# The router's ranking of the tokens moved into the mixture-of-depths block of a six-layer decoder kernel

## What was changed

`rank_block` is gone, and `depths_block` does its work beside the network. GpSimd has no work left in it. The normalised tiles (`xn`) and the outputs (`y`) are kept whole, 64 tiles each. Scores come from one VectorE operation per tile that subtracts the mean, multiplies by the router's vector and sums the row into `dot` (`accum_out`); a single small operation scales them by the deviation. The five comparisons stand on VectorE between the evacuations (`kept`) of outputs. The sum `x + xn` is made on ScalarE, in place in `g.x`, from step 5 on (`twice`). The products by the weights (`final`) run once the weights are there, two chunks per step until they have caught up, and each chunk is stored after that. `p_t` has one buffer in place of two (`p_r` takes the bank). The loops of `sweep` in this block are written out. `ROWS_AT` is 5, `TURN_AT` 9 and `TWICE_AT` 5; `turn(n)` transposes chunk n once the copy of chunk n-1 is made, and `outputs(j)` waits, as before, for the evacuation of chunk j-2, which is `kept(j - 2)`.

```diff
@@ TensorE @@
+                turn(0)
+                for k in range(CHUNKS):
+                    if k + 1 < CHUNKS:
+                        turn(k + 1)
+                    if k == ROWS_AT:
+                        pe.wait_ge(S["score"], 1)
...
+                        last.then_inc(S["rows_done"], 1)
+                    if k == TURN_AT:
+                        pe.wait_ge(S["weights"], 1)
...
+                        last.then_inc(S["turned"], 1)
+                    pe.wait_ge(S["xt"], k + 1)
+                    for f in range(NF):
+                        need(pe, S["gelu"], (k - 1) * NF + f + 1)
+                        mm(p_h[:, f, :], w1[:, f * PARTS:(f + 1) * PARTS], xt[:, k % 2, :],
+                           start=True, stop=True).then_inc(S["hidden"], 1)
+                    if k > 0:
+                        outputs(k - 1)
+                outputs(CHUNKS - 1)
@@ ScalarE, after the four GELUs of step k @@
+                    if k == ROWS_AT:
+                        act.wait_ge(S["rows"], 1)
+                        A(sig[:], rows[:], ACT.Sigmoid).then_inc(S["sig"], 1)
+                    for c in (2 * (k - TWICE_AT), 2 * (k - TWICE_AT) + 1):
+                        if inside(c, CHUNKS):
...
+                                last = A(g.x[:, t, :], g.x[:, t, :], ACT.Identity,
+                                         scale=raised[:, t:t + 1], bias=offset[:, t:t + 1])
+                            last.then_inc(S["twice"], 1)
@@ VectorE @@
+                def dotted(first, end):
+                    for t in range(first, end):
+                        need(dve, S["dot"], t - 1)
+                        v.scalar_tensor_tensor(dots[:, t % 2, :], g.x[:, t, :], g.mean[:, t:t + 1],
+                                               wrt[:], ALU.subtract, ALU.mult,
+                                               accum_out=dot[:, t:t + 1]).then_inc(S["dot"], 1)
...
+                dve.wait_ge(S["router_in"], 16)
+                dve.wait_ge(S["weights_in"], 16 * len(loads))
+                dotted(0, TILES // 2)
+                for k in range(4, 8):
+                    normed(k)
+                kept(0)
+                dotted(TILES // 2, TILES)
+                dve.wait_ge(S["dot"], TILES)
+                v.tensor_tensor(score[:], dot[:], g.rstd[:], ALU.mult).then_inc(S["score"], 1)
+                kept(1)
+                for k in range(8, CHUNKS):
+                    normed(k)
+                kept(2)
+                kept(3)
...
+                for j in range(8, CHUNKS):
+                    for _ in range(2):
+                        if done < j - 1:
+                            final(done)
+                            done += 1
+                    kept(j)
+                for j in range(done, CHUNKS):
+                    final(j)
@@ program @@
-            g.weight = m.sb("weight", [PARTS, TILES])
             norm_block(nc, g, "norm5")
-            rank_block(nc, g, io)
             depths_block(nc, g, io, out)
```

More of the change, by code:

```diff
@@ L1344, in _ @@
                             v.bn_stats(g.stat[:, t, :], g.x[:, t, :]).then_inc(S["stats"], 1)
[L1349 to L1448, removed]
@@ L1479, in _ @@
                     sp.dma_start(to[:], io[name]).then_inc(S["weights_in"], 16)
[L1481 to L1487, removed]
+                sp.dma_start(wrt[:], io["mod_wr"]).then_inc(S["router_in"], 16)
+                sp.dma_start(tri[:], io["earlier"]).then_inc(S["order_in"], 16)
+                for k in range(CHUNKS):
+                    sp.wait_ge(S["res"], k + 1)
+                    sp.dma_start(out[:, tiles(k), :], y[:, tiles(k), :]).then_inc(S["stored"], 16)
+                sp.wait_ge(S["stored"], 16 * CHUNKS)
             @block.tensor
@@ L1520, in _, with turn @@
-                sweep(pe, CHUNKS, 1, 1, step)
+                def turn(n):
+                    pe.wait_ge(S["xn"], PER_CHUNK * (n + 1))
+                    need(pe, S["xt"], n)
+                    for u in range(PER_CHUNK):
+                        last = nc.tensor.transpose(p_t[:, u * D:(u + 1) * D],
+                                                   xn[:, n * PER_CHUNK + u, :],
+                                                   g.const[:, C_ID:C_ID + 128])
+                    last.then_inc(S["transposed"], 1)
@@ new lines, in outputs @@
+                def outputs(j):
+                    pe.wait_ge(S["gelu"], (j + 1) * NF)
+                    need(pe, S["kept"], j - 1)
+                    for u in range(PER_CHUNK):
+                        for f in range(NF):
+                            last = mm(p_y[:, j % 2, u * D:(u + 1) * D],
+                                      gel[:, j % 2, f, u * D:(u + 1) * D], w2[:, f, :],
+                                      start=(f == 0), stop=(f == NF - 1))
+                    last.then_inc(S["out"], 1)
@@ L1522, in _ @@
+                outputs(CHUNKS - 1)
             @block.scalar
             def _(act):
+                A = nc.scalar.activation
                 act.wait_ge(S["weights_in"], 16 * len(loads))
[L1526 to L1538 removed]
@@ L1539, in _, with keep @@
-                sweep(act, CHUNKS, 1, 0, step)
-            @block.gpsimd
-            def _(pool):
-                def step(k, par):
-                    need(pool, S["xn"], PER_CHUNK * (k + 1))
-                    need(pool, S["res"], k - 1)
-                    nc.gpsimd.tensor_tensor(
-                        tiles(xs[:, par, :]), g.x[:, bass.ts(k, PER_CHUNK), :],
-                        tiles(xn[:, par, :]), ALU.add).then_inc(S["sum"], 1)
-                sweep(pool, CHUNKS, 0, 0, step)
+                def keep(n):
+                    act.wait_ge(S["transposed"], n + 1)
+                    need(act, S["hidden"], NF * (n - 1))
+                    nc.scalar.copy(xt[:, n % 2, :], p_t[:]).then_inc(S["xt"], 1)
@@ new lines, in kept, with final @@
+                def kept(j):
+                    dve.wait_ge(S["out"], j + 1)
+                    v.tensor_tensor(y[:, tiles(j), :],
+                                    p_y[:, j % 2, :].rearrange("p (u d) -> p u d", d=D),
+                                    bc(b2[:].rearrange("p (o d) -> p o d", o=1),
+                                       PARTS, PER_CHUNK, D), ALU.add).then_inc(S["kept"], 1)
+                def final(j):
+                    dve.wait_ge(S["twice"], j + 1)
+                    dve.wait_ge(S["kept"], j + 1)
+                    for t in range(j * PER_CHUNK, (j + 1) * PER_CHUNK):
+                        last = v.scalar_tensor_tensor(y[:, t, :], y[:, t, :], weight[:, t:t + 1],
+                                                      g.x[:, t, :], ALU.mult, ALU.add)
+                    last.then_inc(S["res"], 1)
@@ new lines, in _ @@
+                own = bc(rows[:].rearrange("p (s o) -> p s o", o=1), PARTS, SEQ, SEQ)
+                others = bc(rows[:].rearrange("p (o s) -> p o s", o=1), PARTS, SEQ, SEQ)
+                v.tensor_tensor(ahead[:], others, own, ALU.is_gt).then_inc(S["step"], 1)
+                kept(4)
+                v.tensor_tensor(same[:], others, own, ALU.is_equal).then_inc(S["step"], 1)
+                dve.wait_ge(S["step"], 2)
+                dve.wait_ge(S["order_in"], 16)
+                kept(5)
@@ new lines, in _ @@
+                v.tensor_tensor(same[:], same[:], tri[:], ALU.mult).then_inc(S["step"], 1)
+                dve.wait_ge(S["step"], 3)
+                v.tensor_tensor(ahead[:], ahead[:], same[:], ALU.add).then_inc(S["step"], 1)
+                dve.wait_ge(S["step"], 4)
+                kept(6)
+                v.tensor_reduce(rank[:], ahead[:], AX.X, ALU.add).then_inc(S["step"], 1)
+                dve.wait_ge(S["step"], 5)
+                dve.wait_ge(S["sig"], 1)
+                v.scalar_tensor_tensor(wgt[:], rank[:], float(KEPT), sig[:], ALU.is_lt, ALU.mult
+                                       ).then_inc(S["weights"], 1)
@@ new lines, in _ @@
+                kept(7)
+                dve.wait_ge(S["turned"], 1)
+                v.tensor_copy(weight[:], p_r[:, SEQ:SEQ + TILES]).then_inc(S["weight"], 1)
+                dve.wait_ge(S["weight"], 1)
+                done = 0
+                for j in range(8, CHUNKS):
[6 more added lines that the diff above has]
+                    final(j)
```

126 lines of the change are left out of this document (56 added, 70 removed).

## The program it belongs to

```python
x = x + _L1_ffn_ref(_layernorm(x, axis=-1), ...)

def _L1_ffn_ref(hidden_states, w_router, W1, b1, W2, b2):
    k = int(S * 0.5)
    scores = jnp.einsum('bsd,d->bs', hidden_states, w_router)
    top_scores, top_idx = jax.lax.top_k(scores, k)
    weights = jax.nn.sigmoid(top_scores)
    selected = jnp.take_along_axis(hidden_states, top_idx[:, :, None], axis=1)
    h = jax.nn.gelu(jnp.einsum('bkd,df->bkf', selected, W1) + b1)
    processed = jnp.einsum('bkf,fd->bkd', h, W2) + b2
    output = hidden_states with weights * processed added at top_idx
```

## The kernel as it stood

| | us |
|---|---|
| median of 3 runs (lowest to highest) | 2147.39 (2143.17 to 2152.14) |
| the profiled execution | 2135.67 |
| its span, first to last instruction | 2133.9 |
| `rank_block`, first DMA issue to that of `depths_block` | 1932.38 to 1999.99 |
| `depths_block` to the end of the span | 1999.99 to 2133.9 |

### Its profile

The page is one execution under the profiler, slowest core; times in us unless marked ns, Lnnn a source line. Parts: engine busy times, 40 slices in busy tenths (PEclk is TensorE's granted clock), DMA queues, the critical chain, the costliest instruction groups (busy, mean ns, idle before and its releaser), DMA issues. The chain is left out here.

```text
span 2133.9 us, 47985 instructions
## 1 busy us (share of the span) xinstructions
PE 1775.2 (83%) x17794; PEld 1342.2 (63%) x17794; DVE 1174.5 (55%) x3134; ACT 1052.3 (49%) x1738; POOL 334.6 (16%) x344
## 2 busy tenths in 40 slices
PE   5878588882599779999999995999978888890499
PEld 2678476661477567777777774677654677670276
DVE  5323499984577614444444443777754555557633
ACT  4522466651588514444544442777746555550243
POOL 0000122220255400000000001011100333333011
PEclk9999799995799959999999996999999899995699
DMA  2399766543111200000000000000002111111001
GB/s 89 85 239 244 194 164 177 159 116 128 44 30 28 73 26 1 1 0 0 0 0 0 0 1 15 1 1 1 1 14 73 58 51 50 49 41 41 16 35 40
DMA packets 114465, 121.97 MB, mean 57 GB/s; under 512 B 15016, under 2 KB 103600, under 8 KB 111280
## 3 DMA queue, kind: packets, MB, share of 16 engines
q1 hardware_dynamic: 114352, 120.42, 20.0%
HBM read 68.47 MB, written 37.75 MB: 50 GB/s over the span
## 5 line engine op out<-in xcount | busy, mean ns | idle before, releaser
L959 DVE SCALAR_TENSOR_TENSOR g_x<-moe_p_y,moe_cw,g_x 128x128 f32 (+1 forms) x512 | 144.2, 345 | 265.6 <-PE moe_p_y L854 256.0
L595 DVE TRANSPOSE_TENSOR_REDUCE core_top<-core_p_s 128x32 bf16<-128x1024 f32 x192 | 239.7, 1248 | 79.0 <-PE core_p_s L717 76.6
L854 PEld LDWEIGHTS moe_p_y<-moe_w,moe_act_t 128*128 128x128 f32 x2048 | 247.5, 192 | 54.1 <-issue 53.7
L912 ACT ACTIVATE moe_act_t<-moe_p_h,moe_b 128x512 f32<-128x512 f32 x256 | 174.3, 687 | 208.5 <-PE moe_p_h L846 205.3
L642 ACT ACTIVATE core_prob<-core_p_s 128x1024 f32<-128x1024 f32 x192 | 196.8, 1025 | 160.6 <-PE core_p_s L687 158.2
L734 PE MATMUL core_p_o<-core_vb,core_prob 128*64 128x36 f32 x6144 | 221.1, 229 | 61.7 <-DVE core_on L628 60.6
L548 POOL TENSOR_TENSOR core_spread<-core_top,g_delta 128x512 bf16<-128x512 bf16 x192 | 200.2, 1043 | 430.2 <-DVE core_top L608 382.4
L734 PEld LDWEIGHTS core_p_o<-core_vb,core_prob 128*64 128x64 f32 x6144 | 200.7, 140 | 89.4 <-issue 63.7
L717 PEld LDWEIGHTS core_p_s<-core_qm,core_kst 64*128 64x128 f32 x3072 | 191.6, 192 | 94.4 <-issue 67.0
L717 PE MATMUL core_p_s<-core_qm,core_kst 64*128 64x128 f32 x3072 | 228.3, 290 | 26.3 <-ACT core_qm L660 26.3
L854 PE MATMUL moe_p_y<-moe_w,moe_act_t 128*128 128x128 f32 x2048 | 249.2, 275 | 0.0
(11 more groups left out here) (184 smaller groups left out, 2519.3 us busy)
## 6 DMA issues: line engine op xcount, KB each, us to landing
bias_scratch<-bias_keep SPq DMA_DIRECT2D x64, 512.0 KB, 7.4
core_bt<-bias_scratch SPq DMA_DIRECT2D x32, 1024.0 KB, 6.0
core_vb<-attn_v SPq DMA_DIRECT2D x384, 36.0 KB, 1.9
core_mt<-in_mask SPq DMA_DIRECT2D x64, 128.0 KB
g_x<-in_x SPq DMA_DIRECT2D x8, 512.0 KB, 7.0
attn_kt<-in_ctx_t SPq DMA_DIRECT2D x4, 1024.0 KB, 7.9
proj_ctx<-in_ctx_t SPq DMA_DIRECT2D x64, 64.0 KB
proj_ctx<-in_ctx_t SPq DMA_DIRECT2D x16, 256.0 KB, 2.6
```

The lines of the kernel that those rows point to most:

```text
L595: v.tensor_reduce(top[:, par, :], p_s[:, slot, :, :].rearrange("p g (n c) -> p (g n) c", c=32), AX.X, ALU.max, apply_transpose=True).then_ ...
L854: last = mm(p_y[:, e % 2, u, :], act_t[:, e % 2, hb, u * D:(u + 1) * D], w3[:, e, hb, :], start=(hb == 0), stop=(hb == 1))
L912: nc.scalar.activation(act_t[:, e % 2, hb, :], p_h[:, e % 2, hb, :], ACT.Silu, bias=b12[:, 2 * e + hb:2 * e + hb + 1]).then_inc(s_a, 1)
L959: last = v.scalar_tensor_tensor(xt_, p_y[:, e % 2, u, :], cw[:, par, u, e:e + 1], xt_, ALU.mult, ALU.add)
```

## On the chip

Faster: a run takes 3.4% less time than it did.

| | us |
|---|---|
| before, median of 4 runs (lowest to highest) | 2145.28 (2140.46 to 2152.14) |
| changed, median of 4 runs | 2077.2 |
| changed, the runs compared | 2065.23, 2074.16, 2080.25 |
| ratio changed to before, 95% interval | 0.9664 (0.9636 to 0.9693) |
| the changed kernel's profiled execution, its span | 2080.25, 2078.0 |

One run of the changed kernel took 2222.32 us at a granted clock of 0.812 and is left out of the ratio. The middle of the other three, 2074.16, lies 0.8 us under the range that was predicted (2075 to 2092), and 6.3 us under the forecast of 2080.5. By the ratio the kernel is 72 us faster (66 to 78), where 66.9 was the sum.

What follows compares the result with a forecast made beforehand. Ranking was taken as serial VectorE work ahead of a TensorE-bound network. Terms -67.6 - 1.3 + 0.7 + 0 + 0.2 + 1.1 = -66.9 took the median 2147.4 to 2080.5 us; own range 2075 to 2087, 8-in-10 range 2075 to 2092.

Steps and rivals of the forecast that it cites:

- The mechanism: Whole change: the ranking, serial time in front, fits into VectorE's free time (over half) during the TensorE-bound network.
- The ranking block: Block ahead of the depths block, first issue 1932.38 to 1999.99, is removed: -67.6 us.
- The start: Start of the depths block: normalising no longer waits for the weights, hidden features from 7.5 us: -1.3, or 0.
- The two turns: Added on TensorE: two turns of the table at 0.35 us each, +0.7 (0.5 to 1.0).
- The scores: VectorE, first half: p = 0.43 us per scoring operation, evacuations 1 and 2 just in time, +0.
- The rival by which two SBUF sources halve this form: VectorE's scores, first half: too slow, TensorE waits for evacuations 1 and 2; +8.2 at p = 0.56, 2088.7; chance 0.20.
- The wait for the weights: VectorE, second half: weights ready at 73.6 us, TensorE asks at 73.65, a tie; +0.2 (0 to 0.5).
- The end: Behind the last evacuation: products of two chunks remain in place of one, 4 x 0.265 = +1.1 us.
- The sum: All terms, whole kernel: -67.6 - 1.3 + 0.7 + 0 + 0.2 + 1.1 = -66.9 us.
- Its own signs: Changed profile: depths block some 67 us earlier, about as long; TensorE unbroken at 1.00; `mod_wgt` waits of tenths.
- Rival (b): Ranking not hidden: all five comparisons on TensorE's path, 22.3 us, 2103; a wait over 2 us before the second turn; chance 0.04.
- Rival (c): Network rounds: waits for evacuations in every round drop TensorE's clock to 1.2 GHz, +112 us, 2192; chance 0.02.

Runs made afterwards that it cites:

- the second profile: The changed kernel, unchanged, profiled and timed again in more rounds: depths block 132.8 us, ratio to the kernel before 0.9677 (0.9655 to 0.9700).

## Afterwards

### Why the prediction was right, and where it failed

**The mechanism** was right: the ranking left the path, the network's stretch stayed TensorE-bound, and no wait took the ranking's place.

**The ranking block**, -67.6: as read. Two profiles of it agree to 0.1 us (67.6 and 67.7), and it is gone.

**The start**, -1.3: hidden features at t = 7.46 (7.5 predicted) in place of 8.81, so -1.35. Behind it the hidden features of chunk 0 took 5.66 (5.77 before), and 4.40 in the second profile; that term, up to -1.4, was not in the sum.

**The two turns**, +0.7: +0.9. The turn itself cost 0.27, less than taken, and each also cost 0.19 in the next matmuls.

**The scores**, p = 0.43 and +0: p = 0.273 and +0. The sum did not change, since everything up to 0.43 was covered; the margin was 10 us and not nil (64 x 0.157). The rival by which two SBUF sources halve this form did not come: its plain form reads 0.348 with two and 0.345 with one, and the scores, with two SBUF sources and a row sum, 0.35. The Trainium skill's "Vector Engine (DVE) Microarchitecture Reference" (Points that are easy to get wrong) states the halving; the rows here differ, and they decide. So the price of a score was too high by 0.157 us, and the sum came out only because the schedule covered either price.

**The wait for the weights**, +0.2: 0, with 0.4 us to spare. The reading that the chain from evacuation 5 and two rounds of TensorE tie was right to 0.4 us, and asking one step earlier did cost the 7.1 that follow from it, and 2.8 more.

**The end**, +1.1: 2.18 - 1.14 = +1.04. From VectorE's last row to the end of the span 2.4 us now, 2.6 before.

**The sum**, -66.9: -67.5 in the traces. So the terms were off by 0.6 together.

**What failed is the lower end of the range.** The step was "Its unknown terms give -67.3 to -65; the runs before spread by -4.2 and +4.8 around their median, so I put its own range at 2075 to 2087". Two things were too small in it. The terms reach -68.8, as the chunk-0 matmuls showed. And the spread of three runs was taken for that of any set, though the prediction itself names a fourth execution, the profiled one, 11.7 us under their median: with it the low end would have been 2147.4 - 67.3 - 11.7 = 2068. Of the 6.3 us between the forecast and the middle run, 0.6 are the terms of the sum, and 2.1 are the base: a fourth run of the kernel before (2140.46) took its median from 2147.39 to 2145.28. The 3.6 that are left lie within the scatter: the layers ahead vary by 17 us, the kernel before differed from itself by 3.4 us in 12 against 17 runs, and the three runs compared stand in the order of their mean granted clocks (2080.25 us at 0.924, 2074.16 at 0.929, 2065.23 at 0.932). What moves that clock stays open.

**Its own signs.** Hidden features from t = 7.5, TensorE unbroken at 1.00 from about t = 13 and no wait of it for `mod_y` came as written, and the wait for `mod_wgt` did not come at all. By the sign "wrong in size if the span falls by less than 60 us" it would have been wrong: the span fell by 55.9, and the block began 56.0 us earlier by the clock, not 67. Both signs took the layers ahead to last as long in every execution, which they don't; the two blocks by themselves lost 67.5.

**Rival (b)** did not come. Its sign, a wait ahead of the second turn, was brought about by asking one step earlier, and cost 10 us; comparisons in a row cost 6.6. The price of 22, all five comparisons on TensorE's path, no run here shows. **Rival (c)** did not come, but its mechanism showed on a small scale in three experiments.

### What to carry to other kernels

Serial work of one engine in front of a stretch that another engine bounds can be had for nothing if each step is put where its result is next wanted; two numbers decide, the buffers between the engines (here two chunks of slack) and the last moment at which the result is asked for. Work out both ends of each wait ahead of time: the three that were tried late cost what the timeline said, and 1.7 to 2.8 us more, since TensorE's granted clock was 0.50 in its first work behind the wait. Judge a change of under 1% by the stretch that it touches, in profiles of both kernels, and time the kernel against itself before believing an interval.

### What was not expected of the hardware

A wait of TensorE in the middle of a busy stretch cost more than its length: 7.1 us brought another 2.8, 7.3 another 2.5, and 4.9 another 1.7, each time in the matmuls directly behind it. The granted clock read 0.50 in the first 4.0, 2.6 and 2.8 us of them, the 1.2 GHz level.

The read of the row sum is an instruction of 0.08 us that starts together with the next score and adds 0.008 us per tile to the start-to-start time.

The attention of the fifth layer, unchanged, took from 278.6 to 291.2 us with the mean granted clock between 0.94 and 0.89. That alone is 0.6% of the kernel.
